# Six of twelve groups of turned context rows, fetched from DRAM instead of turned again, in the last stage of an attention kernel

## What was changed

The first six chunks of each batch's turned context come by DMA from `ctxT` in DRAM into two new buffers, `cT_back`; the fetch for a pair is issued when the second score part of the pair before is done. TensorE turns only the last six chunks (6 groups for a pair instead of 12), and `ctxT` in SBUF halves. In the DRAM copy each chunk's 125 rows lie as three squares of 32 and one of 29, so the score matmuls over fetched chunks are split into one over the whole squares and one over the last. The context of the first pair isn't in DRAM: its first six chunks are turned ahead of the loop and copied into the same layout.

```diff
 ROUND = 1.5 * 2.0 ** 23
 Q_MAX, Q_MIN = 127.0, -128.0
 CLIP = 1e-5
-NG = 2 * NJ
+NF = UC
+NG = SC - NF
...
-        ctxT = [sb(f"ctxT{h}", [P, DC, SC, SP_]) for h in range(2)]
+        ctxT = [sb(f"ctxT{h}", [P, DC, SC - NF, SP_]) for h in range(2)]
+        cT_back = [sb(f"cT_back{h}", [P, DC, NR, NF, Q]) for h in range(2)]
...
         NGB = NG // 2
-        BY_ACT, BY_DVE = (0, 2, 4, 6, 7, 8, 9, 10, 11), (1, 3, 5)
+        PAD = NR * Q - SP_
+        cT_back_loaded = sem("cT_back_loaded")
+        head_done, head_copied = [[sem(f"head_{what}{m}") for m in range(2)] for what in ("turned", "copied")]
...
 
         def group(g):
 
-            m, h, n = g // 4, g % 4 // 2, g % 2
-            return h, m * PART + 2 * n
+            return g % 2, NF + g // 2 * 2
+
+        def head(n):
+
+            return n % 2, n // 2 * 2
+
+        def copy_head(copy, n):
+
+            h, c0 = head(n)
+            for k in range(DC):
+                to, cols = cT_back[h][:, k, :, c0:c0 + 2, :], t_view(n)[:, :, k, :]
+                copy(to[:, 0:NR - 1].rearrange("p m c s -> p c m s"), cols[:, :, 0:(NR - 1) * Q].rearrange("p c (m s) -> p c m s", s=Q))
+                last = copy(to[:, NR - 1, :, 0:Q - PAD], cols[:, :, (NR - 1) * Q:SP_])
+            last.then_inc(head_copied[n % 2], 1)
...
+            def fetch_turned(p):
+                for h in range(2):
+                    sp.dma_start(cT_back[h][:, :, :, :, :].rearrange("p k m c s -> p k (m c s)"),
+                                 dram["ctxT"][p * 4 + 2 * h].rearrange("(k p) m s -> p k (m s)", p=P)).then_inc(cT_back_loaded, 16)
...
             def body(p, q, first, last, i=0):
+                if not (isinstance(p, int) and p == NP - 1):
+                    sp.wait_ge(s_done, p * 3 + 2)
+                    fetch_turned(p + 1)
                 if not last:
                     for m in range(PARTS):
                         sp.wait_ge(part_read, p * PARTS + m + 1)
...
             def transpose_group(p, q, g, i):
                 h, c0 = group(g)
-                if g % 4 == 0:
-                    pe.wait_ge(ctx_loaded[q][g // 4], i * 32 + 32)
-                if not (isinstance(p, int) and p == 0 and g < 2):
+                if g in (0, 2):
+                    pe.wait_ge(ctx_loaded[q][1 + g // 2], i * 32 + 32)
+                if isinstance(p, int) and p == 0 and g < 2:
+                    pe.wait_ge(head_copied[g], NF // 2)
+                else:
                     pe.wait_ge(t_copied[g % 2], p * NGB + g // 2)
...
+            def transpose_head(n):
+                h, c0 = head(n)
+                if n in (0, 4):
+                    pe.wait_ge(ctx_loaded[0][n // 4], 32)
+                if n >= 2:
+                    pe.wait_ge(head_copied[n % 2], n // 2)
+                for c in range(2):
+                    for k in range(DC):
+                        last = nc.tensor.transpose(t_view(n)[:, c, k, :], ctx_in[0][:, h, c0 + c, k * P:(k + 1) * P],
+                                                   mem["ident"][0:SP_, 0:SP_])
+                last.then_inc(head_done[n % 2], 1)
...
             def attention_scores(p, parts):
                 if 0 in parts:
                     pe.wait_ge(xnT_copied, p + 1)
+                    if isinstance(p, int) and p == 0:
+                        for m in range(2):
+                            pe.wait_ge(head_copied[m], NF // 2)
+                    else:
+                        pe.wait_ge(cT_back_loaded, p * 32)
+                if 1 in parts:
                     for m in range(2):
                         pe.wait_ge(t_copied[m], p * NGB + NGB)
+                WHOLE = (NR - 1) * Q
                 for n in parts:
-                    for k in range(DC):
-                        for h in range(2):
-                            rows = slice(h * HALF, (h + 1) * HALF)
-                            last = nc.tensor.matmul(ps_s[rows, n, 0:500], xnT[:, k, rows],
-                                                    ctxT[h][:, k, 4 * n:4 * n + 4, :].rearrange("p c s -> p (c s)"),
-                                                    start=k == 0, stop=k == DC - 1)
+                    c0, c1 = 4 * n, 4 * n + 4
+                    mid = min(max(NF, c0), c1)
+                    scores_at = ps_s[:, n, 0:500].rearrange("p (c s) -> p c s", c=4)
+                    pieces = []
+                    if mid > c0:
+                        pieces += [(slice(0, mid - c0), slice(0, WHOLE)), (slice(0, mid - c0), slice(WHOLE, SP_))]
+                    if c1 > mid:
+                        pieces.append((slice(mid - c0, 4), slice(0, SP_)))
+                    for cs, cols in pieces:
+                        for k in range(DC):
+                            for h in range(2):
+                                rows = slice(h * HALF, (h + 1) * HALF)
+                                if c0 + cs.start >= NF:
+                                    keys = ctxT[h][:, k, c0 + cs.start - NF:c0 + cs.stop - NF, :]
+                                elif cols.start == 0:
+                                    keys = cT_back[h][:, k, 0:NR - 1, c0 + cs.start:c0 + cs.stop, :].rearrange("p m c s -> p c m s")
+                                else:
+                                    keys = cT_back[h][:, k, NR - 1, c0 + cs.start:c0 + cs.stop, 0:Q - PAD]
+                                to = scores_at[rows, cs, cols]
+                                if cols.stop == WHOLE:
+                                    to = to.rearrange("p c (m s) -> p c m s", s=Q)
+                                last = nc.tensor.matmul(to, xnT[:, k, rows], keys, start=k == 0, stop=k == DC - 1)
                     last.then_inc(s_done, 1)
...
-            def readout(p, q, n):
-
+            def readout(p, q, n, i=0):
+
+                if n == 0:
+                    pe.wait_ge(ctx_loaded[q][0], i * 32 + 32)
...
                 attention_scores(p, (1, 2))
                 if not first:
                     network_in(p - 1)
-                ahead(0, 1)
+                ahead(0)
                 if not first:
                     network_up(p - 1, 0)
-                ahead(2, 3)
+                ahead(1, 2)
                 probs_transpose(p)
-                ahead(4, 5)
-                readout(p, q, 0)
+                ahead(3)
+                readout(p, q, 0, i)
                 readout(p, q, 1)
-                ahead(6)
+                ahead(4)
                 if not first:
                     network_up(p - 1, 1)
                 readout(p, q, 2)
-                ahead(7)
                 readout(p, q, 3)
-                ahead(8)
+                ahead(5)
                 if not last:
                     if not first:
                         pe.wait_ge(h_read, p * 2)
                     norm_transpose(p + 1)
-                ahead(9)
                 readout(p, q, 4)
-                ahead(10, 11)
                 readout(p, q, 5)
                 if not first:
                     network_turn(p - 1)
...
                     pe.wait_ge(x3_ready, p + 1)
                     network_down(p - 1)
 
+            for n in range(NF):
+                transpose_head(n)
             for g in range(NG):
                 transpose_group(0, 0, g, 0)
...
                 ahead(2)
                 copy_probsT(p)
-                ahead(4, 6)
+                ahead(4)
                 if not first:
                     tanh(p - 1, 1)
-                ahead(7, 8)
+                ahead(5)
                 if not last:
                     copy_normT(p + 1)
-                ahead(9, 10, 11)
                 if first:
                     for n in range(3 * DC):
                         copy_weights(n)
                 if not first:
                     copy_hqT(p - 1)
 
+            for n in range(0, NF, 2):
+                act.wait_ge(head_done[0], n // 2 + 1)
+                copy_head(lambda to, cols: nc.scalar.activation(to, cols, ACT.Copy), n)
...
                 copy_probsT(p, 2)
-                ahead(5)
                 if not last:
...
             V.memset(var[:, 1:2], 1.0).then_inc(var_ready, 1)
+            for n in range(1, NF, 2):
+                dve.wait_ge(head_done[1], n // 2 + 1)
+                copy_head(V.tensor_copy, n)
             magnitudes()
```

More of the change, by code:

```diff
@@ L1719, in copy_group @@
                 act.wait_ge(t_done[g % 2], p * NGB + g // 2 + 1)
-                nc.scalar.activation(ctxT[h][:, :, c0:c0 + 2, :], t_view(g).rearrange("p c k s -> p k c s"), ACT.Copy)\
+                nc.scalar.activation(ctxT[h][:, :, c0 - NF:c0 - NF + 2, :], t_view(g).rearrange("p c k s -> p k c s"), ACT.Copy)\
                     .then_inc(t_copied[g % 2], 1)
@@ L1811, in copy_group @@
                 dve.wait_ge(t_done[1], p * NGB + g // 2 + 1)
-                V.tensor_copy(ctxT[h][:, :, c0:c0 + 2, :], t_view(g).rearrange("p c k s -> p k c s")).then_inc(t_copied[1], 1)
```

(1 more changed line is left out.)

## The computation

```python
def _L1_xattn_ref(hidden_states, memory_tokens, memory_mask):
    scale = 1.0 / jnp.sqrt(jnp.asarray(D, hidden_states.dtype))
    scores = jnp.einsum('bsd,bmd->bsm', hidden_states, memory_tokens) * scale
    scores = jnp.where(memory_mask[:, None, :], scores, neg_inf)
    attn = jax.nn.softmax(scores, axis=-1)
    readout = jnp.einsum('bsm,bmd->bsd', attn, memory_tokens)
...
    x = x + _L0_xattn_ref(_layernorm(x, axis=-1), ctx_2048, ...)
    x = x + _L0_ffn_ref(_layernorm(x, axis=-1), ...)
    x = x + _L1_xattn_ref(_layernorm(x, axis=-1), ctx_2048, mask_BxS2_bk0)
    x = x + _L1_ffn_ref(_layernorm(x, axis=-1), L1_ffn_w1, L1_ffn_w2, L1_ffn_w3)
```

## Where the time went without the edit

| | before |
|---|---|
| median time | 1578.58 us |
| the profiled execution | 1578.74 us, span 1577.0 us |
| TensorE busy in the span | 1423.7 us (90%) |
| VectorE / ScalarE / GpSimd busy | 80% / 65% / 43% |
| 1400 to 1500 us: TensorE busy | 98.01 of 100 us, granted clock 1.00 |
| 1400 to 1500 us: DMA share, rate | 0.71, 172 GB/s |
| 1400 to 1500 us: VectorE / ScalarE busy | 73.21 / 43.87 us |
| two groups of transposes in a row, at 1411.12 us | 1.02 us for 8 records |

### Profiler output for the unedited kernel

One profiled execution on the slowest core, in us unless ns is written; L12 is line 12 of the kernel. 1 busy time (PEld: TensorE's weight loads), 2 busy tenths in 40 slices (PEclk: granted clock), 3 DMA queues, 4 the chain that ended last, 5 costly groups with the idle time before them and its releaser, 6 DMA issues. The chain is left out here.

```text
span 1577.0 us, 35734 instructions
## 1 busy us (share of the span) xinstructions
PE 1423.7 (90%) x11191; PEld 1246.8 (79%) x11191; DVE 1257.0 (80%) x2992; ACT 1027.6 (65%) x2154; POOL 675.5 (43%) x952
## 2 busy tenths in 40 slices
PE   7899999999999999999528999999988899999995
PEld 6898989989889999899528999999984555655562
DVE  5888878788887878888688999999955677777774
ACT  5777778787778787777418777777744444444341
POOL 3354444454544545445345444444424333333321
PEclk9999999999999999999658999999998999999997
DMA  7677777777777777775054767677657576667730
GB/s 170 167 219 199 211 203 209 206 198 207 204 210 195 216 199 213 202 208 145 13 185 156 236 214 225 221 220 229 199 138 169 121 183 159 158 152 179 180 90 9
DMA packets 166517, 284.57 MB, mean 180 GB/s; under 512 B 13076, under 2 KB 122988, under 8 KB 166473
## 3 DMA queue, kind: packets, MB, share of 16 engines
q1 hardware_dynamic: 157209, 268.82, 61.5%
q0 software_dynamic: 3552, 9.70, 3.1%
q10 hardware_dynamic: 5712, 5.51, 1.0%
HBM read 227.36 MB, written 56.62 MB: 180 GB/s over the span
## 5 line engine op out<-in xcount | busy, mean ns | idle before, releaser
L264 POOL TENSOR_TENSOR ctx_lo<-ctx_first,ctx_hi 125x512 fp32r<-125x512 f32 x192 | 238.3, 1241 | 392.4 <-ACT ctx_hi L496 392.3
L55 PE MATMUL ps_k<-wk_hi,cT_hi 128*128 128x256 f32 x768 | 230.2, 300 | 20.7 <-POOL cT_lo L272 14.7
L55 PE MATMUL ps_g<-ctx_hi,fk_hi 125*128 125x258 f32 x768 | 222.6, 290 | 27.6 <-ACT gsum L510 17.1
L610 DVE TENSOR_TENSOR fk_lo<-fk,fk_hi 125x512 fp32r<-125x512 f32 x192 | 176.6, 920 | 58.2 <-ACT fk_hi L504 54.8
L56 PE MATMUL ps_g<-ctx_lo,fk_hi 125*128 125x258 f32 x768 | 217.1, 283 | 0.0
L57 PE MATMUL ps_g<-ctx_hi,fk_lo 125*128 125x258 f32 x768 | 216.9, 282 | 0.0
L56 PE MATMUL ps_k<-wk_lo,cT_hi 128*128 128x256 f32 x768 | 215.3, 280 | 0.0
L57 PE MATMUL ps_k<-wk_hi,cT_lo 128*128 128x256 f32 x768 | 215.2, 280 | 0.0
L504 ACT ACTIVATE fk_hi<-fk 125x512 fp32r<-125x512 f32 x192 | 120.4, 627 | 143.8 <-DVE fk L604 143.8
L1151 POOL CAST wo_hi<-wo 128x256 fp32r<-128x256 f32 x231 | 110.2, 481 | 174.6 <-PE ps_h L57 174.4
L55 PEld LDWEIGHTS ps_g<-ctx_hi,fk_hi 125*128 125x128 f32 x768 | 145.2, 189 | 37.0 <-ACT gsum L510 22.0
(11 more groups left out here) (315 smaller groups left out, 4168.4 us busy)
## 6 DMA issues: line engine op xcount, KB each, us to landing
ctxT<-squares SPq DMA_DIRECT2D x240, 192.0 KB, 3.1
cT_in<-ctxT SPq DMA_DIRECT2D x60, 768.0 KB, 4.4
ctx_first<-in_ctx SPq DMA_DIRECT2D x63, 672.0 KB
wi<-in_L_ffn_Wi SPq DMA_DIRECT2D x21, 1408.0 KB, 7.5
wo<-in_L_ffn_Wo SPq DMA_DIRECT2D x21, 1408.0 KB, 9.0
ctx_second<-in_ctx SPq DMA_DIRECT2D x24, 896.0 KB
c_ctx<-in_ctx SPq DMA_DIRECT2D x24, 896.0 KB
rows_out<-ex_y ACTq DMA_DIRECT2D x21, 256.0 KB, 7.4
```

What stands on the lines that cost most here:

```text
L55: nc.tensor.matmul(out, lhs[0], rhs[0], start=start, stop=False)
L264: nc.gpsimd.tensor_tensor(mem["ctx_lo"][:, j % 3, :, 0:D], rows(j), mem["ctx_hi"][:, j % 3, :, 0:D], ALU.subtract).then_inc(clo_done, 1)
L610: nc.vector.tensor_tensor(fk_lo[:, j % 2], fk[:, j % 2], fk_hi[:, j % 2], ALU.subtract).then_inc(flo_done, 1)
```

## On the chip

Change in run time: +1.1%.

The changed kernel takes 1598.66 us, the median of four runs (1590.79 to 1600.81), against 1579.12 us before; the ratio is 1.0112, 95% interval [1.0082, 1.0142]. Measured again beside the last experiment it took 1597.23 us, ratio 1.0105 [1.0058, 1.0153]. So it is slower by about 1.1%, where 0.9% faster was forecast. The profiled execution is the quickest of the first set: 1590.79 us, span 1589.0 us.

The account below looks back on a forecast made before the run. TensorE (20.6 us a pair) and, as second limit, DMA (20.9) were taken to bound it at 21.0 us a pair: 1.0 less over about 14 pairs, plus a little in the first and last, 14.5 together. Predicted 1564 us, range 1554 to 1576.

Parts of the forecast that it names:

- Six groups of transposes a pair go, 3.0 us: TensorE, each pair: six groups of four transposes removed, two in a row taking 1.02 us, so about 3.0 us go.
- The smaller score matmuls add 1.1 us: TensorE, first two score parts of a pair: splitting 500 columns into pieces adds 0.7 to 1.3 us, taken as 1.1.
- the prices of the single pieces: TensorE score matmuls: 0.17 us for 384 columns, 0.12 for 250, 0.08 to 0.10 for each small piece.
- VectorE and ScalarE lose six copies a pair, which is off the path: ScalarE and VectorE, each pair: six copies fewer, claimed to be off the path; no time counted.
- The DMA engines need 14.9 + 6.0 = 20.9 us a pair and are the second limit: DMA engines, each pair: 14.9 us busy before plus 6.0 for the fetch, 20.9 us, the second limit.
- a quiet stretch: Middle of a pair, DMA nearly idle: the fetch is issued into it and has until the next pair's scores.
- The fetch's 6.0 us: DMA, each pair: the fetch adds 1.57 MB, at 262 GB/s 6.0 us.
- Part of the gain (0.5 us) goes to the wait for the exponentials: TensorE before turning the probabilities: about 0.5 of the 3.0 us only lengthens the 0.46 us idle, leaving 2.5 us.
- The forecast of 20.6 for TensorE alone: TensorE, each pair: 22.0 - 2.5 + 1.1 = 20.6 us needed.
- The way to the slow side, 1602 us: Fetch at first-stage speed, 8.8 us on top of 14.9: 23.7 us a pair, near 1602 us; slower had chance 0.10.
- context loads come late for the transposes that read them: Clause of the slow case: at 23.7 us of DMA a pair, TensorE's transposes get their context loads late.

Follow-up runs that it names:

- the last experiment: Changed kernel with VectorE copying the turned probabilities' first third before the fourth transpose group, and without the context's first-third load from the third pair on: 1559.78 us.

## Afterwards

### Why the prediction was wrong

The main cause: the change closed a loop. It moved the first transposes that read the third part of the context load from late in a pair to a place ahead of the turned probabilities, while the load of that part still takes 16 us from the issue of the first part, and that issue waits for the readout, which waits for the probabilities. The way back through the loop held a new wait of 1.37 us, because VectorE copied the fourth group of transposes before the probabilities although TensorE now made it after them. 16.2 + 5.9 = 22.1 us a pair, with TensorE busy only 18.5 of them, against 22.0 before. The waits for the third part, 1.6 us or more, and for VectorE's copy, 1.37 us, took back all of the 3.0 us that TensorE no longer worked. With VectorE's two copies exchanged, and nothing else, the kernel took 1569.76 us, 0.5% less than before, where the change took 1598.66.

An undisturbed pair is thus only 0.1 us longer than before. The 9.3 us by which thirteen pairs grew in the profile are, as an estimate from its rows, 1.3 us of this, 3.8 us because the third part came later than 16.2 us in most pairs (16.5 on average over twelve), and 4.6 us because TensorE worked at half clock behind three of the waits; together 9.7, close to the 9.3.

- Six groups of transposes a pair go, 3.0 us: right. TensorE's busy time over 22 us fell from 21.54 to 18.54 us.
- The smaller score matmuls add 1.1 us: this term was mis-sized (the prices of the single pieces add up to 0.7 to 1.2, not to 1.3). Score parts 2 and 3 took 3.56 us after and 3.51 before, part 1 took 1.86 and 1.85. Pieces of 58 to 192 columns came in at their share of the columns.
- VectorE and ScalarE lose six copies a pair, which is off the path: this step failed. The copies left are in an order, and the order was no longer TensorE's. It made the 1.37 us wait for the readout in every pair, and exchanging the two copies gave 29 us back.
- The DMA engines need 14.9 + 6.0 = 20.9 us a pair and are the second limit: this step failed in kind. It took the loads as a rate. What counted was how long after its issue the third part lands, 16 us, and how soon it is now wanted. The same load took about 16 us before as well (first issue at 1395.16, the engines quiet by 1411), but its third part was first read 25.5 us after that issue. The engines were busy 19.4 of the 22 us, less than the sum, and still the part came late. Nor did the fetch find a quiet stretch: when it was issued, the loads kept the engines full for another 4 us (share 1.05 from 1417 to 1421). Without the fetch the wait for the third part stayed, and the time was 1585.63 us; without the first third's load, which stands ahead of the third in the queue, it was 1573.71. The fetch's 6.0 us were mis-sized as well: it moved at 400 GB/s, so 1.57 MB are about 4 us, an estimate.
- Part of the gain (0.5 us) goes to the wait for the exponentials: right in kind, but in the changed kernel it is hidden behind the longer wait for the third part. With that wait gone it was 0.2 us more than before, and 1.0 us of waits came behind VectorE's chain of the hidden layer. With both new waits gone (VectorE's copies exchanged, and the load of the first third left out, so that old rows are read) a pair took 20.6 us and the kernel 1559.78. The forecast of 20.6 for TensorE alone has the same number from another sum, since the smaller score matmuls that it charged cost next to nothing and the waits it left out cost as much: that the two agree is luck.
- The way to the slow side, 1602 us, came near the measured time by a wrong reason: it had the fetch slow. Its clause that "context loads come late for the transposes that read them" was the mechanism, for another cause.
- Not foreseen at all: behind some of the new waits, of 1.7 to 2.9 us, TensorE came back at half clock; the profile of before has no such pair after 1236 us. Three pairs in the profile show the probabilities turned in 2.6 to 2.8 us instead of 1.48, and the leg behind the wait 7.4 to 7.5 us instead of 5.9; in a second profile of the same kernel, of an execution that took 1593.45 us, four pairs lost 7.1 us so, against 4.6 here. Whether more such pairs are what brings the median to 1598.66 is likely and not shown, as no slower execution was profiled.

What stays open: removing the fetch gave 13 us in the medians, and exchanging the copies 29, of which the profiles show 8 and 21; and why the third part lands after 15.8 us in one pair and 17.5 in another.

### What to carry to other kernels

When a change takes work out of an order that several engines share, write the new order of each engine beside the others, and look for the first reader of every load: the time from issue to landing that was hidden behind the removed work is part of the sum. A share of busy DMA time says whether the bytes fit, not whether they come in time. If a buffer is freed by the work that waits for the next load, add up both legs of the loop, and compare that with the busy time of the engine that you mean to relieve.

### What the runs showed of the hardware

- Score matmuls on 64 output columns of the array cost hardly more in pieces than whole: 1000 columns in pieces of 192, 58, 250 and 500 took 3.56 us for 32 records, where two of 500 took 3.51 for 16, and 384 + 116 columns took 1.86 us, where 500 took 1.85.
- The fetch, packets of 3 KB read from a tensor in DRAM that the kernel wrote, moved at 389 to 400 GB/s (windows 1261 to 1264 and 1421 to 1424 us); the context loads, which read 4 KB pieces, at 243 to 277 GB/s. Which side of the loads is slow was not tried.
- Behind some waits TensorE came back at 1.2 GHz, and their length alone doesn't tell which. In the changed kernel's profile the waits for the third part of 1.74, 2.06 and 2.60 us (ending at 1510.32, 1260.70 and 1285.29 us) were followed by a mean granted clock of 0.59, 0.56 and 0.55 over about the next 3 us. Behind waits of 2.50 us (ending at 1354.34), 2.17 us and another 1.74 us (ending at 1376.58) the probabilities were turned in 1.48 us, at full clock.
